# Attention values for two steps at a time, and other engines, steps and orders around them, in a one-core transformer layer

## What was changed

- Values: one call makes the products of two steps, in odd slots only, into a bank of 512 columns; ScalarE copies them out in one instruction (the last pair in two). Four buffers for probabilities instead of three.
- Maxima: the high part of the maxima is made by ScalarE, ahead of the exponentials of its slot; VectorE makes the low part, after the slot's second maxima. One buffer instead of two.
- Outputs: the normalisation of the first four output chunks goes from VectorE to GpSimd; four instead of five chunks take their inverse sums through DRAM; other slots.
- The first layer norm of the first four token tiles goes from VectorE to ScalarE.
- Loads of x1, of the bias row and of the first gate, up and down weights are issued in other slots; the first loads are split; ScalarE has a small copy early; the last output is normalised and stored in two halves, from two queues.
- The mask of later keys is kept once and read with a broadcast.

```diff
-    PROBS = 3
+    PROBS = 4
...
-    LOAD_X1_AT = {23: 0, 25: 1, 29: 2, 30: 3}
-    WEIGHTS_AT = {27: 0, 28: 1}
+    LOAD_X1_AT = {25: 0, 26: 1, 29: 2, 30: 3}
+    WEIGHTS_AT = {31: 0, 32: 1}
+    BO_ROWS_AT = 24
     WO_AT = range(23, 27)
-    BO_AT = {27: 0, 28: 1, 29: 2, 31: 3, 35: 4, 36: 5, 37: 6, 38: 7}
-    GU_AT = range(32, 34)
-
-    BOUNCED = 5
+    BO_AT = {28: (0,), 29: (1,), 30: (2,), 31: (3,), 33: (4,), 36: (5, 6), 37: (7,)}
+    GU_AT = {33: 0, 34: 1}
+
+    BOUNCED = 4
...
     def inverse_at(ch):
 
-        return UNIT * ch + UNIT + LAGV + (2 if ch < BOUNCED else 1)
+        return UNIT * ch + UNIT + LAGV + 2 if ch < BOUNCED else (32, 33, 37)[ch - BOUNCED]
 
     def o_at(ch):
 
-        return inverse_at(ch) + (3 if ch < BOUNCED else 6 - ch)
+        return inverse_at(ch) + (3 if ch < BOUNCED else 0)
...
         @block.sync
         def _(sp):
-            for c in range(C):
+            sp.dma_start(w_raw[:, 0, D:D + P], w_qkv[0:P, D:D + P]).then_inc(k_w_in, 16)
+            sp.dma_start(x_raw[0][:, 0, T:HALF], xT[0:P, T:HALF]).then_inc(x0_in, 16)
+            sp.dma_start(w_raw[:, 0, 3 * P:D], w_qkv[0:P, 3 * P:D]).then_inc(q_w_in, 16)
+            sp.dma_start(w_raw[:, 0, D + P:QKV], w_qkv[0:P, D + P:QKV]).then_inc(w_in[0], 16)
+            for c in range(1, C):
...
-                if i >= STEPS + LAGV - 1:
-                    last_outputs(i - (STEPS + LAGV - 1))
+                if i == STEPS + LAGV:
+                    last_outputs(0)
+                    last_outputs(1)
...
+            def normalise_o(ch):
+                par = ch % 2
+                pool.wait_ge(inverse_in, 16 * (ch + 1))
+                for gi in range(2):
+                    pool.wait_ge(o_in[par][gi], 32 * (ch // 2 + 1))
+                nc.gpsimd.tensor_tensor(o_raw[:, par, :], o_raw[:, par, :], o_sum[:, par, :], ALU.mult).then_inc(o_norm, 1)
...
             def pv(s):
-                half, g, b = at(s)
-                pe.wait_ge(masked, s + 1)
+
+                half, g, _ = at(s)
                 if s:
-                    pe.wait_ge(o_out, s)
+                    pe.wait_ge(o_out, s // 2)
...
-                row = (4 * half + 2 * b) * KV + g
-                for j in range(REP):
-                    mm(bank[6][32 * j:32 * j + 32, 0:T], v_ones[:, row, :, :].rearrange("p d two -> p (d two)"),
-                       probs[:, s % PROBS, 0:3:2, j, :], True, False, True)
-                for j in range(REP):
-                    last = mm(bank[6][32 * j:32 * j + 32, P:T], v_ones[:, row + KV, :, :].rearrange("p d two -> p (d two)"),
-                              probs[:, s % PROBS, 1, j, :], False, True, True)
+                for b in range(2):
+                    row = (4 * half + 2 * b) * KV + g
+                    pe.wait_ge(masked, s + b + 1)
+                    for j in range(REP):
+                        mm(bank[6][32 * j:32 * j + 32, b * T:b * T + T], v_ones[:, row, :, :].rearrange("p d two -> p (d two)"),
+                           probs[:, (s + b) % PROBS, 0:3:2, j, :], True, False, True)
+                    for j in range(REP):
+                        last = mm(bank[6][32 * j:32 * j + 32, b * T + P:b * T + T],
+                                  v_ones[:, row + KV, :, :].rearrange("p d two -> p (d two)"),
+                                  probs[:, (s + b) % PROBS, 1, j, :], False, True, True)
                 last.then_inc(pv_done, 1)
...
-                if i >= LAGV:
-                    pv(i - LAGV)
+                if i >= LAGV and (i - LAGV) % 2:
+                    pv(i - LAGV - 1)
...
+            def high_maxima(m):
+                act.wait_ge(max_t, m + 1)
+                if m >= 1:
+                    act.wait_ge(max_in[(m - 1) % 2], 32 * ((m - 1) // 2 + 1))
+                nc.scalar.copy(max_rows[:, 0, :], bank[7][0:UH, 0:T]).then_inc(max_hi, 1)
+
             for i in range(STEPS + LAGV):
+                if i and i % UNIT == 0 and i <= STEPS:
+                    high_maxima(i // UNIT - 1)
                 if LAG2 <= i < STEPS + LAG2:
                     probabilities(i - LAG2)
-                if i >= LAGV:
-                    copy_o(i - LAGV)
+                if i >= LAGV and (i - LAGV) % 2:
+                    copy_o((i - LAGV) // 2)
...
+            act.wait_ge(shift1_done, 1)
+            for tt in range(TTH):
+                nc.scalar.activation(x1[:, tt, :], x1[:, tt, :], ACT.Identity, bias=shift[:, tt:tt + 1],
+                                     scale=rstd[:, tt:tt + 1]).then_inc(x1_done, 1)
             o_hi(2 * C - 1, last_columns(0), 0)
...
+            act.wait_ge(last_out_done, 2)
+            act.dma_start(out[N - P:N, D // 2:D], y[:, 1, D // 2:D]).then_inc(stored[1], 16)
...
             dve.wait_ge(std_done, 1)
             then(nc.vector.reciprocal(rstd[:, 0:TTH], std[:, 0:TTH]))
-            for tt in range(TTH):
-                normalise(x1[:, tt, :], x1[:, tt, :], tt, x1_done)
+            nc.vector.scalar_tensor_tensor(out=shift[:, 0:TTH], in0=mean_var[:, 0:TTH, 0], scalar=-1.0, in1=rstd[:, 0:TTH],
+                                           op0=ALU.mult, op1=ALU.mult).then_inc(shift1_done, 1)
             for b in range(2):
                 last_outputs(b)
...
-            normalise(y[:, k, :], y[:, k, :], tt, last_out_done)
+            for cols in (slice(0, D // 2), slice(D // 2, D)):
+                normalise(y[:, k, cols], y[:, k, cols], tt, last_out_done)
```

More of the change, by code:

```diff
@@ L132, in layer @@
         identity_bf = keep("identity_bf", [P, P], BF16)
[L133 to L136, removed]
+        later_keys = keep("later_keys", [P, P], BF16)
+        rows = keep("rows", [P, 2, T], F32)
+        ones32, zeros32, max_rows = rows[32:64, 0, :], rows[64:96, 0, :], rows[0:UH].bitcast(F32R)
         neg_max = keep("neg_max", [P, 2, 2, UH], F32)
@@ L162, in layer @@
         r_k1 = region(32 * KB)
-        r_p = region(18 * KB)
+        r_p = region(24 * KB)
         KT = [tile("KT", [P, 2, KV, HALF], F32R, r) for r in (r_k0, r_k1)]
@@ L208, in layer @@
         x_in = [sem(f"x_in{c}") for c in range(C)]
+        k_w_in, q_w_in, x0_in, table_in = sem("k_w_in"), sem("q_w_in"), sem("x0_in"), sem("table_in")
         x2_in = [sem(f"x2_in{c}") for c in range(C)]
@@ L242, in layer @@
         var2_done, std2_done, out_done = sem("var2_done"), sem("std2_done"), sem("out_done")
-        shift_done, last_out_done = sem("shift_done"), sem("last_out_done")
+        shift1_done, shift_done, last_out_done = sem("shift1_done"), sem("shift_done"), sem("last_out_done")
         dve_step = sem("dve_step")
@@ L304, in stack_queries @@
                 engine.wait_ge(st_done, 3 * UNIT * (m + 1))
-                engine.dma_start(QT[3:P:32, pairs, :].bitcast(F32), zeros32[:, :]).then_inc(q_in[m], 16)
+                engine.dma_start(QT[3:P:32, pairs, :].bitcast(F32), zeros32).then_inc(q_in[m], 16)
             for r in range(3):
@@ L360, in key_ones @@
                 for a in range(2):
-                    sp.dma_start(KT[half][W4 * a + 3:W4 * a + W4:32, a, :, :].bitcast(F32), ones32[:, :]).then_inc(ones_in[half], 16)
+                    sp.dma_start(KT[half][W4 * a + 3:W4 * a + W4:32, a, :, :].bitcast(F32), ones32).then_inc(ones_in[half], 16)
             def maxima(u):
@@ L370, in maxima @@
                     sp.dma_start(QT[row:row + W4 + 1:W4, pairs, :].bitcast(F32),
-                                 max_rows[:, u % 2, r, :].bitcast(F32)).then_inc(max_in[u % 2], 16)
+                                 max_rows[:, r, :].bitcast(F32)).then_inc(max_in[u % 2], 16)
             def last_outputs(b):
                 rows, cols = slice(W4, 2 * W4), last_columns(b)
-                sp.wait_ge(o_out, STEPS - 1 + b)
+                sp.wait_ge(o_out, STEPS // 2 + b)
                 sp.dma_start(o_sum[rows, 1, cols], o_cols[1:P:2, 1, cols]).then_inc(last_in[b], 16)
@@ L382, in outputs @@
                 ch, gi = group // 2, group % 2
-                sp.wait_ge(o_out, 2 * group + 2)
+                sp.wait_ge(o_out, group + 1)
                 if ch >= 2:
@@ L433, in _ @@
             weights(sp, I_TILES - 1, 0)
[L434 to L438, removed]
+            for tt in range(TT - 1):
+                sp.wait_ge(out_done, tt + 1)
                 sp.dma_start(out[tt * P:(tt + 1) * P, :], y[:, tt % 2, :]).then_inc(stored[tt % 2], 16)
+            sp.wait_ge(last_out_done, 1)
+            sp.dma_start(out[N - P:N, 0:D // 2], y[:, 1, 0:D // 2]).then_inc(stored[1], 16)
             for k in range(2):
-                sp.wait_ge(stored[k], 16 * TT // 2)
+                sp.wait_ge(stored[k], 16 * (TT // 2 + k))
         @block.gpsimd
@@ L445, in _ @@
             nc.gpsimd.memset(zeros[:, :], 0.0).then_inc(zeros_set, 1)
-            nc.gpsimd.memset(ones32[:, :], 1.0).then_inc(const_rows, 1)
-            nc.gpsimd.memset(zeros32[:, :], 0.0).then_inc(const_rows, 1)
+            pool.wait_ge(zeros_set, 1)
+            nc.gpsimd.memset(ones32, 1.0).then_inc(const_rows, 1)
```

(79 more changed lines are left out.)

## The program it belongs to

```python
x = L0_attn_x                                  # (4, 256, 512)
q = (x @ Wq + bq)  # 32 heads of 16;  k, v: 8 heads of 16, each shared by 4 query heads
scores = einsum('bhqd,bhkd->bhqk', q, k) / sqrt(16) + causal mask
out = softmax(scores) @ v;  out = out @ Wo + bo
x = layernorm(x + out)
gate, up = (x / 128) @ w_gate.T, (x / 128) @ w_up.T        # 512 -> 1376
inter_q = trunc(clip(silu(gate) * up * 128, -128, 127))
down = trunc(clip((inter_q @ w_down.T) * 128, -128, 127))  # 1376 -> 512
x = layernorm(x + down)
```

## Baseline

| | kernel before |
|---|---|
| time, median of 3 | 333.1 us |
| the profiled execution: its time, its span | 332.31 us, 330.6 us |
| TensorE busy (share of the span) | 318.2 us (96%) |
| TensorE weight loads busy | 244.1 us (74%) |
| VectorE, ScalarE, GpSimd busy | 207.3, 150.0, 133.1 us |
| mean granted TensorE clock | 0.995 |
| first products and chunks, until the loop | 0 to 33 us |
| attention loop, with the projection in its last slots | 33 to 150 us |
| rest of the projection, hand-over | 150 to 172 us |
| gate, up and down products | 172 to 318 us |
| tail | 318 to 330.6 us |

### Its profile

The page is one execution under the profiler, slowest core; times in us unless marked ns, Lnnn a source line. Parts: engine busy times, 40 slices in busy tenths (PEclk is TensorE's granted clock), DMA queues, the critical chain, the costliest instruction groups (busy, mean ns, idle before and its releaser), DMA issues.

```text
span 330.6 us, 5315 instructions
## 1 busy us (share of the span) xinstructions
PE 318.2 (96%) x1896; PEld 244.1 (74%) x1896; DVE 207.3 (63%) x386; ACT 150.0 (45%) x283; POOL 133.1 (40%) x99
## 2 busy tenths in 40 slices
PE   8999999999999969999999999999999999999991
PEld 4876766667666647777788888888888888888891
DVE  6748794765878853869987353535353535366675
ACT  5841265655776848552354523433233322143232
POOL 9767532322457965985130714431443130000000
PEclk9999999999999999999999999999999999999997
DMA  7499326033375572001031222022201000000111
GB/s 222 141 276 320 108 72 212 28 123 145 107 242 182 165 235 95 32 35 63 0 133 59 95 97 95 7 88 95 95 25 71 1 0 0 2 32 32 65 63 64
DMA packets 19278, 32.44 MB, mean 98 GB/s; under 512 B 4408, under 2 KB 6200, under 8 KB 19256
## 3 DMA queue, kind: packets, MB, share of 16 engines
q1 hardware_dynamic: 15864, 25.34, 23.1%
q10 hardware_dynamic: 3392, 6.82, 6.5%
HBM read 17.04 MB, written 2.18 MB: 58 GB/s over the span
## 4 chain that ended last, share of the span: by engine, by line
PE 86%; DMA 4%; SPq 4%; DVE 2%; ACT 2%; issue 1%; POOL 0%; DVEq 0%; ACTq 0%; POOLq 0%
PE bank L538 85%; SPq L291 2%; DMA QT<-max_rows 2%; DMA QT<-first_lo 2%; SPq L404 1%; PE bank L722 1%; ACT x1T_hi L912 1%; PE bank L650 1%; DVE stats L1249 0%; DVE y L1247 0%; ACT first_hi L854 0%; SPq L312 0%; DVE mag L1195 0%; DVE q_int L1244 0%; ACT sign L1010 0%
## 5 line engine op out<-in xcount | busy, mean ns | idle before, releaser
L538 PE MATMUL bank<-x1T_hi,gate_up_hi 128*128 128x512 f32 x176 | 68.7, 390 | 0.0
L538 PE MATMUL bank<-x1T_hi,gate_up_lo 128*128 128x512 f32 x176 | 68.5, 389 | 0.0
L538 PE MATMUL bank<-x1T_lo,gate_up_hi 128*128 128x512 f32 x176 | 68.5, 389 | 0.0
L872 ACT ACTIVATE probs<-bank 128x512 f32<-128x512 f32 x96 | 50.4, 598 | 28.9 <-PE bank L538 28.9
L474 POOL TENSOR_SCALAR_AFFINE_SELECT probs<-probs 128x1024 f32<-128x1024 f32 x32 | 35.9, 1123 | 45.8 <-ACT probs L872 45.8
L496 POOL TENSOR_TENSOR gate_up_lo<-gate_up_raw,gate_up_hi 128x1024 fp32r<-128x1024 f32 x11 | 27.2, 2475 | 64.6 <-ACT gate_up_hi L899 64.6
L1206 DVE TENSOR_TENSOR val<-silu_g,bank 128x512 f32<-128x512 f32 x22 | 15.1, 687 | 55.5 <-PE bank L538 54.4
L1083 DVE TENSOR_REDUCE neg_max<-bank 128x2 f32<-128x512 f32 x64 | 40.9, 679 | 0.0
L980 ACT ACTIVATE sign<-val 128x512 bf16<-128x512 f32 x22 | 13.9, 632 | 57.9 <-DVE val L1206 57.9
L538 PE MATMUL bank<-KT,QT 128*128 128x512 f32 (+1 forms) x128 | 38.7, 408 | 0.0
L538 PEld LDWEIGHTS bank<-x1T_hi,gate_up_lo 128*128 128x128 f32 x176 | 33.0, 188 | 6.9
(11 more groups left out here) (106 smaller groups left out, 515.6 us busy)
## 6 DMA issues: line engine op xcount, KB each, us to landing
gate_up_raw<-w_gate_up SPq DMA_DIRECT2D x9, 512.0 KB, 3.3
QT<-chunk_hi SPq DMA_DIRECT2D x10, 256.0 KB
w_down_raw<-w_down SPq DMA_DIRECT2D x9, 256.0 KB, 3.6
x<-x_tok ACTq DMA_DIRECT2D x4, 512.0 KB, 3.7
out<-y SPq DMA_DIRECT2D x8, 256.0 KB, 2.0
o_raw<-o_cols SPq DMA_DIRECT2D x15, 128.0 KB
wqkv_raw<-w_qkv SPq DMA_DIRECT2D x8, 192.0 KB, 3.5
QT<-chunk_lo SPq DMA_DIRECT2D x5, 256.0 KB
```

The lines of the kernel that those rows point to most:

```text
L538: return nc.tensor.matmul(out, lhsT, rhs, start=start, stop=stop, skip_group_check=shared)
L872: nc.scalar.activation(dst, src, ACT.Exp, scale=SCALE).then_inc(exp_done, 1)
```

## On the chip

The kernel now needs 2.8% more time.

The changed kernel takes 341.69 us (median of 4, 339.73 to 344.17); the kernel before, measured beside it, 333.06 us (median of 4). The ratio is 1.0277, 95% interval 1.0222 to 1.0331: slower by 2.8%. The profiled execution took 344.17 us with a span of 342.4 us (before: 332.31 and 330.6), so the two traces differ by 11.8 us. TensorE was busy 320.3 us (before 318.2), and its mean granted clock went from 0.995 to 0.976. The profiled execution is the slowest of the four.

What follows compares the result with a forecast made beforehand. TensorE sets the pace, busy 318.2 of 330.6 us. Savings of 3 (merged values), 2.5 (maxima stall), 0.6 (hand-over) and 0.1 us (ends) sum to 6.2: 333.1 - 6.2 = 326.9 us, range 324.0 to 330.5.

Steps and rivals of the forecast that it cites:

- Merged value products: Attention loop: two steps' value products together drop 16 of 32 pairs of weight-load gaps, 5.3 us at most; counted 3 us.
- The stall of 2.72 us on the maxima near slot 30: TensorE waits for maxima landing late beside next-stage weight loads; issuing those three steps later saves about 2.5 us.
- Hand-over at the end of the loop: With x1 on ScalarE instead of VectorE, TensorE's 0.66 us wait at the last outputs' end goes: 0.6 us less.
- the low part comes later: Maxima: high part moves 0.4 us from VectorE to ScalarE, which has room, but low part comes later; counted nothing.
- First loads and last store: Kernel's two ends: splitting them gives 0.1 us, as TensorE is still in warm-up products when first operands come.
- The way to the other side: Uneven steps cost 0.3 us in each of 16 pairs, later maxima and weight loads stall 3 us: 335 us; slower 0.05.

## Review

### Why the prediction was wrong

The prediction was 326.9 us, range 324.0 to 330.5, faster; the kernel went from 333.06 to 341.69 us.

**What failed, and the main cause.** The sum had no term for the normalisation of the first four output chunks, which moves from VectorE to GpSimd, and for the low part of each, which GpSimd then makes one slot later. The prediction does not speak of GpSimd or of the inverses' way through DRAM at all; it put this move at nothing without a reason, and so did not ask whose buffers the low part frees. The move is the cause of the measured outcome, and above all the slot of the low part: with the low part alone moved back into its slot, and the normalisation left on GpSimd, the changed kernel took 332.93 us (1.0035 of the kernel before, interval 1.0005 to 1.0066). With both put back as before, the normalisation on VectorE too, it took 330.64 us (0.9956, interval 0.9914 to 0.9997), and this part alone, put into the kernel before, took it to 346.22 us (1.0406, interval 1.0318 to 1.0494).

The way of the delay: low part of chunk 0 done at 87.91 instead of 84.44 us; SyncE, which waits for it, stores sums and inverses later; the round trip through DRAM (3.17 us for the write) stands in SyncE's program ahead of the maxima; the maxima leave 2.5 us after they are ready; TensorE stands 4.45 us near slot 22, and 4.00 us near slot 30. The delay is about half of the first wait. The other half is slower landing: the maxima were taken up 5.8 us after their issue, against 3.7 us without a wait where the low part was in time. With the inverses' round trip moved to ScalarE's queue the maxima left in time, the longest wait fell to 2.32 us and the time to 335.95 us. What beside them slows the landing no run shows.

Each stall was followed by some 5.5 us at half clock, which the prediction did not think of at all. In the traced execution, the slowest of four, the clock took about 5.5 us in this way beside the 8.45 us of the two waits: the products from slot 20 to slot 32 kept TensorE busy 37.82 us against 32.34 us with the normalisation on VectorE, and the clock was 0.86 on average there (1.00 with VectorE and in the kernel before).

TensorE's clock falling behind a wait for a DMA is what the Trainium skill describes (TensorE: Matmul & The Clock Gate, section "HAM oscillation — how this bites in real kernels"): TensorE idles for data and then begins the next work at half rate. The traces agree: 0.50 and 0.52 behind waits of 4.00 and 4.45 us, 1.00 in the window of the wait of 2.72 us.

**Merged value products, 3 us less by fewer gaps between weight loads: a gain is shown, the size about right.** The six pairs between slots 8 and 20 took 40.90 instead of 42.32 us, 1.4 us or 0.24 us a pair, and 42.31 us again with single steps in the changed kernel; 3 us for 16 pairs were forecast, 0.19 a pair. Undoing the merge alone cost 3.0 us by the medians (344.64 against 341.69 us), with overlapping intervals; the two traced executions differ by 1.1 us. The Trainium skill (TensorEngine Tiling (Array Packing), section "Key Properties") says that changing the tiling mode drains TensorE. The gaps of 0.13 and 0.20 us before and behind the narrow value loads of the kernel before fit this but do not show it, as gaps of 0.15 us stand there also between loads of the full 128 x 128 (before the bf16 load at 63.02 us, for one).

**The stall of 2.72 us on the maxima near slot 30, 2.5 us less by later weight loads: wrong as measured, as the loads are only one thing that makes the maxima late.** In the changed kernel a stall of 4.00 us stood in the same place, since the maxima left 2.0 us after they were ready, and one of 4.45 us came near slot 22. The cause that the prediction gave is likely, but no run moved the weight loads alone. With the later weight loads and the normalisation on VectorE only 0.2 us of waits for the maxima are left, and slots 20 to 32 took 32.58 instead of 36.12 us, 3.5 us less, merged values included. Near slot 30 the maxima were taken up 5.9 us after their issue in the changed kernel, but 7.3 us in the kernel before and 8.0 us in the kernel before with GpSimd's part put in, both of which have the weight loads beside them; in the last the maxima also left 3.5 us late, and TensorE waited 6.18 us.

**Hand-over at the end of the loop, 0.6 us less: wrong.** From slot 32 to the first gate product it took 37.88 instead of 37.28 us, although TensorE was busy 0.8 us less there (35.82 against 36.62 us, with four merged pairs). VectorE no longer spends 4.42 us there on x1, but the last outputs' first half now comes a step later, and TensorE waits 0.23 and 0.63 us for them where it waited 0.66 us once. The larger new wait stands ahead of them, 1.01 us before the first product of the output projection:

```profile
137.44 0.42 DVE rows L1137
...
138.06 0.47 PE L555 MATMUL bank<-wo_hi,oT_hi 128*128 128x512 f32 x1 [1.01 <-issue]
```

The profile names no releaser, but TensorE's program waits at this place for the low part of the last maxima, which ends at 137.86 us, 0.2 us before it goes on. The low part comes later now that ScalarE makes the high part and VectorE the low part behind the slot's maxima, and slot 32 has no value products to fill the time. The prediction said that the low part comes later and counted nothing for it. No run undid it.

**First loads and last store, 0.1 us less: wrong at the start.** TensorE's first transpose of the maxima, in slot 4, came at 35.33 instead of 34.19 us. By the trace the split brought the first query weights later, now the third DMA of SyncE's queue: ScalarE waited 2.35 us for them, and TensorE's first real product began at 6.44 instead of 5.30 us:

```profile
5.98 0.43 ACT L864 CAST wqkv_hi<-wqkv_raw 128x128 fp32r<-128x128 f32 x1 [2.35 <-DMA wqkv_raw<-w_qkv]
...
6.44 0.70 PE L555 MATMUL bank<-xT_hi,wqkv_hi 128*128 128x512 f32 x2 [0.81 <-ACT wqkv_hi L864]
```

Another 0.7 us was lost up to slot 8. VectorE now makes a chunk's low part behind the maxima of the slot, and TensorE's transpose of the values waits 1.32 us for it; the forecast had no term for this. Both stand in every version of the changed kernel, and are read from the traces only; no run undid them. From the first gate product to the end it was 0.3 us shorter.

**The way to the other side** that the prediction named, 335 us by uneven slots and later maxima, had a stall on the maxima right and its reasons wrong: with even slots the stalls were the same (8.8 us in two waits, 344.64 us), and the first weight loads were issued at 136.12 us, behind both.

With the one harmful part taken out, the rest of the change comes to 330.64 us, 0.44% below the kernel before (interval 0.03% to 0.86%), just above the forecast range. By the two traces slots 8 to 32 gain 1.4 + 3.5 = 5.0 us, near the 5.5 us forecast for merging and the later weight loads, and the start and the hand-over give about half of it back (0.92 + 0.70 + 0.98 us).

### What to carry to other kernels

When work moves to an idle engine, look at what waits for its results, not at its busy share: here a low part of 1.3 us, one slot later in GpSimd's program, was worth 8.8 us (8.0 us by the ratios), because it frees a buffer for a DMA queue whose later entries TensorE needs. In a queue that is issued in program order, put what the busiest engine needs ahead of anything that waits for another DMA to land, or give the two different queues. And price a new stall of TensorE with the clock behind it: in the traced execution the waits of 4 us cost about 7 us each (by estimate, the wait and half of the 5.5 us behind it); over the four executions the mean clock went from 0.976 to 0.988, so the part of the clock varies.

### What was not expected of the hardware

A wait of TensorE of 4.45 us took the granted clock to 0.84 within the wait and to 0.52 for 5.6 us behind it; one of 4.00 us took it to 0.90 and then 0.50 for 5.5 us. With the inverses' round trip on ScalarE's queue a wait of only 2.32 us was followed by a clock of 0.76 between 99.00 and 103.58 us, while in the kernel before a wait of 2.72 us left it at 1.00. Which waits lower the clock is not settled by the length of the wait in these runs. How long the same 2 x 16 KB of maxima need to land also varied more than expected: at most 3.7 us from issue to use at 90.39 us with the low part in time, 5.8 us in the changed kernel. The write of 16 KB of inverses to DRAM took 3.17 us in the changed kernel at 89.15 us.
